# A stage's first layer norm moved into the stage before it, and two weight blocks quantised ahead of the first statistics

### What does this kernel compute?

```python
def _layernorm(x, axis=-1, eps=1e-5):
    m = jnp.mean(x, axis=axis, keepdims=True)
    v = jnp.var(x, axis=axis, keepdims=True)
    return (x - m) / jnp.sqrt(v + eps)

def _absmean_core(W):                       # ternary weights
    gamma = jnp.mean(jnp.abs(W)) + EPS
    Ws = W / gamma
    Wq = jnp.sign(Ws) * jnp.minimum(jnp.round(jnp.abs(Ws)), 1.0)
    return (Wq, gamma)

# second block, W_fc (4096, 1024), W_proj (1024, 4096)
h = jnp.einsum('btd,hd->bth', x, absmean(W_fc))
h = jax.nn.gelu(h, approximate=False)
h = layernorm(h, ln_w, ln_b)
return jnp.einsum('bth,dh->btd', h, absmean(W_proj))

# third block, 16 heads of 64: causal softmax attention; its projections
q_BSHK = jnp.einsum('BSE,EHK->BSHK', x_BSE, w_q)
k_BMHK = jnp.einsum('BSE,EHK->BSHK', x_BSE, w_k)
v_BMHK = jnp.einsum('BSE,EHK->BSHK', x_BSE, w_v)

x = L0_attn_x                               # (16, 2048, 1024) float32
x = x + _layernorm(_L0_attn_ref(_layernorm(x, axis=-1), ...), axis=-1)   # x1
x = x + _layernorm(_L0_ffn_ref(_layernorm(x, axis=-1), ...), axis=-1)    # x2
x = x + _layernorm(_L1_attn_ref(_layernorm(x, axis=-1), ...), axis=-1)
x = x + _layernorm(_L1_ffn_ref(_layernorm(x, axis=-1), ...), axis=-1)
```

### Which lines change?

The tensors and semaphores are rearranged so that the layer norm of the projection stage's tile 0 is done by the feed-forward stage, as if it were a ninth tile of its own (index 8): the sync engine loads tile 0 of x2 into the feed-forward input buffer 0, ScalarE casts and squares it, TensorE sums it after the second output chunk of the last tile, and VectorE normalises it into a buffer that both stages share. The projection stage then begins with the key projection of tile 0. The feed-forward stage's end no longer waits for the store of its last tile of x2; the projection stage waits for it where it first writes over the store's source (the cast of tile 1), and where it loads that tile (tile 7). The projection stage loads its input tiles 1 and 2 at once when it begins. At the beginning of the feed-forward stage VectorE quantises weight blocks 0 and 1 before it takes up the statistics of tile 0, not after the layer norm.

```diff
@@ phase2
     xin = [dr["p2_xin0"], x1in]
+    xln = dr["p3_xln0"]
...
-    xln = A.alloc("p2_xln", 128, EC * TT, BF16)
...
-    d_st = [sem(f"p2_x2_stored{i}") for i in range(2)]
+    d_st = [sem("p2_x2_stored0"), dr["p2_x2_stored1"]]
...
+        def next_stage_x_in():
+            e.wait_ge(d_st[0], 16 * (NT // 2))
+            e.dma_start(out=v3(xin[0]), in_=chunk_view(dr["x2"], 0, 0, TT)).then_inc(d_x[0], 16)
...
-        e.wait_ge(d_st[0], 16 * (NT // 2))
-        e.dma_start(out=v3(dr["p3_xin0"]),
-                    in_=chunk_view(dr["x2"], 0, 0, TT)).then_inc(dr["p3_xin0_in"], 16)
+        next_stage_x_in()
...
@@ phase2, gpsimd
-        for b in range(2):
-            e.wait_ge(d_st[b], 16 * (NT // 2))
+        e.wait_ge(d_st[0], 16 * (NT // 2))
@@ phase2, vector
+        quant(0)
+        quant(1)
         e.wait_ge(s1mm, 1)
         variance(sm, sq, var1, v1)
         e.wait_ge(d_x[0], 16)
         ln1(0)
-        quant(0)
-        quant(1)
...
-            if i + 1 < NT:
-                e.wait_ge(s1mm, i + 2)
-                variance(sm, sq, var1, v1)
-                e.wait_ge(d_x[(i + 1) % 2], 16 * ((i + 1) // 2 + 1))
-                ln1(i + 1)
+            e.wait_ge(s1mm, i + 2)
+            variance(sm, sq, var1, v1)
+            e.wait_ge(d_x[(i + 1) % 2], 16 * ((i + 1) // 2 + 1))
+            ln1(i + 1)
             proj_out(i)
@@ phase2, scalar
-            if i + 1 < NT:
-                e.wait_ge(d_x[(i + 1) % 2], 16 * ((i + 1) // 2 + 1))
-                for c in range(0, EC, 2):
-                    cast_in(i + 1, c)
-                rstd(var1, v1, i + 2, rs1, r1)
+            e.wait_ge(d_x[(i + 1) % 2], 16 * ((i + 1) // 2 + 1))
+            for c in range(0, EC, 2):
+                cast_in(i + 1, c)
+            rstd(var1, v1, i + 2, rs1, r1)
@@ phase2, tensor
-                if dc == 1 and i + 1 < NT:
+                if dc == 1:
                     ln1_sums(i + 1)
@@ phase3
-    xin = [dr["p3_xin0"], A.alloc("p3_xin1", 128, EC * TT, F32)]
-    xln = [A.alloc(f"p3_xln{i}", 128, EC * TT, BF16) for i in range(2)]
+    xin = [dr["p2_xin0"], A.alloc("p3_xin1", 128, EC * TT, F32)]
+    xln = [dr["p3_xln0"], A.alloc("p3_xln1", 128, EC * TT, BF16)]
...
@@ phase3, sync
-            if i >= 2:
-                e.wait_ge(xcast, i - 1)
-                e.wait_ge(xl, i - 1)
+            if i >= 3:
+                e.wait_ge(xcast, i - 2)
+                e.wait_ge(xl, i - 2)
+            if i == NT - 1:
+                e.wait_ge(d_last, 16 * (NT // 2))
             e.dma_start(out=v3(xin[i % 2]),
                         in_=chunk_view(dr["x2"], s, tt * TT, TT)).then_inc(d_x[i % 2], 16)
@@ phase3, vector
         def cast_in(i):
-            e.wait_ge(d_x[i % 2], 16 * (i // 2 + 1))
-            if i > 0:
-                e.wait_ge(smm, i)
+            e.wait_ge(d_x[i % 2], 16 * ((i + 1) // 2))
+            if i == 1:
+                e.wait_ge(d_last, 16 * (NT // 2))
+            else:
+                e.wait_ge(smm, i - 1)
...
-        cast_in(0)
-        variance(0)
-        ln_apply(0)
         for i in range(NT):
@@ phase3, scalar
-        rstd(0)
         for i in range(NT):
@@ phase3, tensor
-        sums(0)
         for i in range(NT):
             if i == 0:
                 e.wait_ge(d_w[0], 16)
-            e.wait_ge(xl, i + 1)
+            if i > 0:
+                e.wait_ge(xl, i)
```

More of the change, by code:

```diff
@@ L731, in phase2 @@
     wpq = A.alloc("p2_wpq", 128, HC * D, FP8)
+    A.off += 8192
     lnw = A.alloc("p2_lnw", 128, HC, F32)
@@ L841, in sync @@
             x_in(i)
-        e.wait_ge(d_st[0], 16 * (NT // 2))
-        e.dma_start(out=v3(dr["p3_xin0"]),
-                    in_=chunk_view(dr["x2"], 0, 0, TT)).then_inc(dr["p3_xin0_in"], 16)
+        next_stage_x_in()
         for b in range(2):
             e.wait_ge(d_w[b], 128)
-            e.wait_ge(d_x[b], 16 * (NT // 2))
+            e.wait_ge(d_x[b], 16 * (NT // 2 + 1 - b))
     def gpsimd(e):
@@ L1119, in ln3_sums @@
             e.wait_ge(zcast, EC * (i + 1))
-            if i + 1 < NT:
-                e.wait_ge(xl, i + 2)
+            e.wait_ge(xl, i + 2)
             sums(s3mm)
@@ L1232, in phase3 @@
     d_w = [dr["p3_wk_in"], dr["p3_wq_in"], sem("p3_wv_in")]
-    d_x = [dr["p3_xin0_in"], sem("p3_x_in1")]
-    sems += d_w[0:2] + d_x[0:1]
+    d_x = [sem(f"p3_x_in{i}") for i in range(2)]
+    d_last = dr["p2_x2_stored1"]
+    sems += d_w[0:2] + [d_last]
     d_q = [sem(f"p3_q_stored{i}") for i in range(2)]
@@ L1287, in sync @@
         for b in range(2):
-            e.wait_ge(d_x[b], 16 * (NT // 2))
+            e.wait_ge(d_x[b], 16 * (NT // 2 - 1 + b))
     def gpsimd(e):
@@ L1346, in variance @@
         def variance(i):
-            e.wait_ge(smm, i + 1)
+            e.wait_ge(smm, i)
             e.tensor_copy(out=var[:, :], in_=sm[:, :])
@@ L1355, in ln_apply @@
         def ln_apply(i):
-            e.wait_ge(rr, i + 1)
+            e.wait_ge(rr, i)
             if i >= 2:
@@ L1423, in rstd @@
         def rstd(i):
-            e.wait_ge(vs, i + 1)
-            if i > 0:
-                e.wait_ge(xl, i)
+            e.wait_ge(vs, i)
+            if i > 1:
+                e.wait_ge(xl, i - 1)
             e.activation(out=rs[:, :], in_=var[:, :], func=AF.Ln, bias=eps[:, 0:1])
@@ L1459, in sums @@
         def sums(i):
-            e.wait_ge(xcast, i + 1)
-            if i > 0:
-                e.wait_ge(xl, i)
+            e.wait_ge(xcast, i)
+            if i > 1:
+                e.wait_ge(xl, i - 1)
             for bank, src in ((sm, xb), (sq, sqx)):
@@ L2184, in build_nc @@
     for name, at, cols, dt in (("p2_xin0", 0, 4096, F32), ("p2_wst0", 16384, 4096, F32),
-                               ("p2_wst1", 32768, 4096, F32), ("p3_xin0", 0, 4096, F32),
+                               ("p2_wst1", 32768, 4096, F32),
                                ("p3_wk", 49152, EC * D, BF16), ("p3_wq", 65536, EC * D, BF16)):
@@ L2188, in build_nc @@
         dr[name + "_in"] = nc.alloc_semaphore(name + "_in")
+    dr["p3_xln0"] = nc.alloc_sbuf_tensor_at("p3_xln0", [128, 4096], BF16, offset=base + 114688)
+    dr["p2_x2_stored1"] = nc.alloc_semaphore("p2_x2_stored1")
     phase1(nc, dr, pb)
```

### What does the profiler show before the change?

How to read it: one execution, slowest core, us unless ns; L and a number is a source line. 1 busy time by engine, 2 the same in 40 slices (tenths; PEclk the granted TensorE clock), 3 DMA queues, 4 the chain that set the end, 5 groups by cost and what they waited for, 6 DMA issues and landing times. The chain is left out here.

```text
span 3813.7 us, 49372 instructions; the slowest of 8 cores (3788.9 to 3813.7 us)
## 1 busy us (share of the span) xinstructions
PE 3090.7 (81%) x16964; PEld 1636.1 (43%) x16964; DVE 2220.8 (58%) x2678; ACT 1833.5 (48%) x2443; POOL 135.0 (4%) x150
## 2 busy tenths in 40 slices
PE   1777787775559999999999399994788987788884
PEld 1666676664224444444444144442333333333331
DVE  2899999995784454354534555644554426544535
ACT  3677777775212333333232122224566764567770
POOL 0000000000000000000000011111000000000000
PEclk7888988887769999999999799995898987889997
DMA  9555565635450110011013333327021222221211
GB/s 199 111 107 101 108 122 111 122 62 131 131 202 1 45 45 34 12 45 45 1 45 89 88 114 112 103 78 225 25 73 31 73 62 93 68 73 30 76 40 44
DMA packets 160544, 312.58 MB, mean 82 GB/s; under 512 B 9264, under 2 KB 85328, under 8 KB 160304
## 3 DMA queue, kind: packets, MB, share of 16 engines
q0 software_dynamic: 60896, 124.20, 14.3%
q1 hardware_dynamic: 90192, 151.66, 13.5%
q10 hardware_dynamic: 9216, 33.56, 2.9%
HBM read 248.31 MB, written 96.73 MB: 90 GB/s over the span
## 5 line engine op out<-in xcount | busy, mean ns | idle before, releaser
L1943 ACT ACTIVATE p_pt<-pd 128x1024 bf16<-128x1024 f32 (+1 forms) x640 | 551.0, 894 | 357.0 <-PE pd L1999 191.1
L1999 PE MATMUL pd<-p_q,p_k 65*128 65x512 bf16 (+3 forms) x1280 | 395.1, 380 | 139.3 <-ACT p_pt L1943 89.9
L1149 PE MATMUL pd<-p_xln,p_wfq 128*128 128x512 bf16 x2048 | 465.3, 382 | 20.9 <-DVE p_wfq L902 20.9
L1170 PE MATMUL pd<-p_hb,p_wpq 128*128 128x512 bf16 x2048 | 452.7, 383 | 27.5 <-DVE p_wpq L902 19.6
L2018 PE MATMUL pd<-p_pt,p_vse 128*128 128x512 bf16 (+3 forms) x1280 | 375.2, 378 | 21.1 <-ACT p_pt L1943 7.6
L1170 PEld LDWEIGHTS pd<-p_hb,p_wpq 128*128 128x128 fp8e4 x2048 | 201.1, 98 | 276.3 <-issue 40.6
L1062 ACT ACTIVATE p_hb<-pd 128x512 bf16<-128x512 f32 x256 | 150.2, 597 | 345.8 <-PE pd L1149 345.5
L1149 PEld LDWEIGHTS pd<-p_xln,p_wfq 128*128 128x128 fp8e4 x2048 | 201.6, 98 | 266.8 <-issue 28.5
L652 PE MATMUL pd<-p_xk,p_wk 128*128 128x256 bf16 x1024 | 147.5, 314 | 187.3 <-DVE p_xk L362 175.4
L1999 PEld LDWEIGHTS pd<-p_q,p_k 65*128 65x128 bf16 x1280 | 121.0, 104 | 343.9 <-issue 278.6
L1828 DVE TENSOR_TENSOR p_ot<-pd,p_rc 64x512 bf16<-64x512 f32 x128 | 88.0, 688 | 280.0 <-ACT p_rc L1953 278.1
(11 more groups left out here) (266 smaller groups left out, 5102.1 us busy)
## 6 DMA issues: line engine op xcount, KB each, us to landing
p_xin<-x SPq DMA_DIRECT2D x16, 2048.0 KB, 8.0
p_xin<-x SPq DMA_DIRECT2D x16, 1024.0 KB
p_w_abs<-WfcT ACTq DMA_DIRECT2D x32, 512.0 KB, 4.9
x<-x SPq DMA_DIRECT2D x16, 1024.0 KB, 16.6
x<-p_o_scaled POOLq DMA_DIRECT2D x32, 512.0 KB, 8.7
p_w_abs<-WprT ACTq DMA_DIRECT2D x32, 512.0 KB, 4.0
p_wst<-WfcT SPq DMA_DIRECT2D x8, 2048.0 KB, 9.0
p_wst<-WprT SPq DMA_DIRECT2D x8, 2048.0 KB, 8.2
```

The costliest lines, as they stand in the source:

```text
L1149: ins = e.matmul(ring[c % 4][:, :], wfq[:, ec * HFF + c * 128: ec * HFF + c * 128 + 128], xln[:, ec * TT:(ec + 1) * TT], start=(ec == 0), ...
L1170: ins = e.matmul(ring[dc % 4][:, :], wpq[:, hc * D + dc * 128: hc * D + dc * 128 + 128], hb[:, hc * TT:(hc + 1) * TT], start=(hc == 0), st ...
L1943: e.activation(out=ptb[G % 4][:, 0:w], in_=sc[G % 2][:, 0:w], func=AF.Exp).then_inc(pex, 1)
L1999: ins = e.matmul(sc[G % 2][:, c0:c0 + w], kst[k % 3][0:65, km * 128:(km + 1) * 128], qst[k % 4][0:65, q0:q0 + w], start=True, stop=(g >= 2))
```

### How fast was the old version?

| | before |
|---|---|
| median of 2 runs | 3810.62 us (3807.92 to 3813.32) |
| profiled execution | 3815.2 us; span of its slowest core 3813.7 us |
| spans of the 8 cores | 3788.9 to 3813.7 us |
| mean granted TensorE clock by core | 0.894 to 0.901 |
| TensorE matmuls busy | 3090.7 us (81%) |
| VectorE busy | 2220.8 us (58%) |
| ScalarE busy | 1833.5 us (48%) |
| GpSimd busy | 135.0 us (4%) |

### What was expected?

The prediction took VectorE's chain to set the first feed-forward tile's end and the projection's start to wait on store, constants and layer norm; 11 us (opening) + 27 (seam) = 38 us, 1.0%, giving 3773 us, range 3761 to 3787.

### Faster or slower?

Run time went down by 0.95%.

| | before | changed |
|---|---|---|
| median, runs timed side by side | 3823.74 us (26 runs, 3807.92 to 4240.79) | 3818.29 us (27 runs, 3771.41 to 4205.51) |
| ratio changed to before | | 0.9905, 95% interval 0.988 to 0.9929 |
| profiled execution, spans of the 8 cores | 3788.9 to 3813.7 us | 3755.3 to 3774.9 us |
| mean of the 8 spans | 3803.5 us | 3765.8 us |
| mean granted TensorE clock by core | 0.894 to 0.901 | 0.899 to 0.905 |

By the ratio the change takes off 0.95%, which is 36 us of 3810.62; the mean core span fell by 37.7 us.

What follows compares the result with a forecast made beforehand.

Steps and rivals of the forecast that it cites:

- the seam: From feed-forward to projection stage: projection starts 31.7 us earlier, less 4.9 us for the ninth tile, leaving 27 us.
- the opening: Start of the feed-forward stage: blocks 0 and 1 quantised in VectorE's idle time gain 11 us of 17.
- The ninth tile: Added to the feed-forward stage: 16 sum matmuls, 3.5 us, and a stall with issue delay, 1.4: 4.9 us back.
- The wait for the last store: End of the feed-forward stage: without this wait the barrier costs some 2 us after the store's issue.
- no new wait: Projection stage's opening: last store and tile 1's load should land within the first key projections, so nothing was counted.
- their collision: Projection stage's opening: transfers in flight collide, first projection tile stalls over 40 us, giving 3820 us; chance of slower 0.01.
- the two blocks fill the 14.29 us of idle time: Feed-forward opening: quantising two blocks takes about 14 us, so moved ahead they just fill VectorE's idle time.
- the third block's load has landed: Feed-forward opening: block 2 can begin about 17 us earlier, its load long landed; before, it waited 2.78 us.
- VectorE is the chain of the first tile: First feed-forward tile: VectorE is nearly always busy until the last block, so its chain sets the tile's end.
- the wait for the first GELU outputs: First feed-forward tile: VectorE must wait as TensorE starts at half clock, so 11 us of the 17 count.
- The level: Whole kernel: a stated time of 3773 us, range 3761 to 3787, after a gain of 38 us.
- Nothing behind the seam changed: Stages behind the seam: they only shift, with no gain or loss of their own counted.

### Why was the prediction right in the change's size, and which steps failed?

The prediction was that quantising the two blocks first gives 11 us, that the seam from the feed-forward to the projection stage gives 27, and that the kernel goes from 3810.62 to 3773 us, between 3761 and 3787. The difference of 38 us was met: the ratio 0.9905 (0.988 to 0.9929) is 36 us, and the mean core span fell by 37.7 us. The stated time was not met: the median is 3818.29 us. And two of the terms were wrong in size, the opening by 2.5 us too small and the seam by 5 us too large, so the close sum is in part luck.

**The main cause of the gain is the projection stage's opening.** Before, that stage filled its constants and then cast, summed and normalised tile 0, with TensorE waiting: 32.6 us from its first instruction to its first key projection. With that layer norm done inside the feed-forward stage's last tile it is 7.4 us, which is the constants alone. This 25.3 us is two thirds of the gain. Inside the last feed-forward tile the extra layer norm is nearly free, as ScalarE and VectorE do it under the second matmul: the stretch from the second tile's statistics to the last store grew by 3.8 us. With only the seam changed the mean core span fell by 21.4 us (ratio 0.9957, 0.9941 to 0.9972).

**The ninth tile: right, a little too dear.** The prediction counted 3.5 us for the 16 sum matmuls, and 1.4 us for the stall behind the layer norm, 4.9 us; measured 3.8.

**The wait for the last store: wrong, and the largest miss.** The prediction took the semaphore wait away from the end of the feed-forward stage and concluded that the projection stage would open some 2 us after the store's 0.90 us issue, about 6.5 us sooner. It opened 9.0 us behind the start of the issue, where it had been 9.5. With the wait put back into the changed kernel it was 9.4. The step that failed is that the semaphore wait alone held the stage's end. Every engine executes a DRAIN at the end of the program's block, and GpSimd's does not end before GpSimd's own store has landed: it took 7.5 to 8.6 us in the changed kernel, ending 0.4 to 0.5 us after the landing, and 0.87 us in the kernel before, where the wait came first. The stage opens 1.5 to 1.6 us after the landing without the wait, and 2.0 to 2.1 us after it with the wait; that difference is all that the wait cost. With the same store issued by the sync engine, the sync engine's DRAIN took 0.09 to 0.13 us with the store in flight, and the stage opened 1.6 us behind the issue. So the seam gave 22 us and not 27: 25.3 for the layer norm and 0.5 for the wait, less 3.8.

What the row of GpSimd's store shows is 0.90 us, and the store is far from done then. The Trainium skill, Perfetto Trace Analysis, section "Summary: the profiler window per engine type", says that for such a software-generated DMA the profile's window ends with the generation of the descriptors and hides the movement of the data; this trace agrees, with 0.90 us in the row and 7.9 us to landing.

**Even without that hold the gain would not have come.** With the store issued by the sync engine the projection stage did open 7.4 us sooner than in the changed kernel. But the prediction also counted no new wait when the last store, two input tiles and the value weights are in flight together, and named their collision as the way to a slower kernel. In that run they were in flight together, and the wait appeared: tile 1 was ready 26.6 us after its load was issued (core 7), TensorE stood still for 7.66 us, the first projection tile grew from 51.3 to 59.7 us, and the kernel was no faster (ratio 0.9902, 0.9874 to 0.9931). The stall is far from the 40 us that the prediction asked for a slower kernel. In the changed kernel GpSimd's hold lets the store land first, so tile 1 comes after 15.5 us (core 1), before the key projection ends. Holding back tile 2's load as well left the first tile at 58.3 us, so tile 2 is not the main culprit. The last store is the likelier one: issued by the sync engine it lies in the same queue as the input tiles, and 8.3 us after the issue of tile 1's load that queue had moved 0.45 MB of the tiles (core 7), against 1.48 MB in the changed kernel (core 1). Whether the load stood behind the store or shared the DMA engines with it stays open. The Trainium skill, DMA: Bandwidth & Descriptors, section "Queues, rings and completion order", says that each DMA engine takes turns between the queues that have work for it, packet by packet. That fits the rest of tile 1's way, from the store's landing to the tile's (core 7, 2136.4 to 2155.3 us), in which the sync engine's queue moved 1.89 MB and GpSimd's 1.87 MB; but no run leaves the value weights out.

**The opening: right in mechanism, too small.** That the two blocks fill the 14.29 us of idle time, that the third block's load has landed by then, and that VectorE is the chain of the first tile all held: the second tile's statistics came 13.5 us earlier, and with this part alone the mean core span fell by 13.8 us. The term was put at 11 us because the wait for the first GELU outputs was overestimated: of the 17 us by which the third block can begin earlier it took off 6, for a TensorE that starts at half clock. TensorE lost only about 2.2 us to the half clock in its first 48 matmuls, and VectorE's wait was 1.96 us (core 1; 1.3 to 2.1 on the eight cores). The Trainium skill, TensorE: Matmul & The Clock Gate, section "Wait — 56ns, not 53.3ns?", gives a distance of 426.7 ns between matmuls of 512 columns at 1.2 GHz and 215.7 ns at 2.4 GHz; this trace agrees, with weight loads 0.43 us apart at the start of the first key projection and 27.79 us for 128 matmuls in the feed-forward stage.

**The level: wrong, and the step that put the stated time out of its range.** The range from 3761 to 3787 us was laid about 3810.62 less 38, and 3810.62 was the median of two executions of the kernel before, 3807.92 and 3813.32. The prediction put at nothing that other executions of the same kernel take far longer. Timed beside the changed kernel, the kernel before had 13 of its 26 executions between 3807.92 and 3818.95 us and the others between 3828.53 and 4240.79, which gives a median of 3823.74. The changed kernel had 12 of its 27 between 3771.41 and 3780.98 us and the others between 3811.59 and 4205.51, which gives 3818.29. So the time stated was missed by 45 us though the difference was right: 13 us are the level of the kernel before, and some 32 come from the two medians, which fall at the edge of the dense group and differ by only 5.4 us, where the middles of the groups lie 39 us apart. The dense group of the changed kernel lies within the stated range. That the share of long executions is no property of the change is suggested by the kernel before itself, which had a median of 3935.34 us over 14 executions in another session, with six of them between 3811 and 3817; what decides the share no run shows.

**Nothing behind the seam changed.** From the first key projection to the end it is 1623.2 us before and 1622.3 after, as predicted. The first tile of it grew from 50.6 to 51.3 us. The 1.3 us before the feed-forward stage, where no instruction differs, are taken for the scatter of executions.

### What carries over to other kernels?

Where a stage begins with a chain across all engines before its first large matmul, do that chain under the matmuls of the stage before: here 25.3 us of waiting became 3.8 us of work. Before pricing a removed wait, look for what else ends at the same moment (the store landed 1.5 us before the stage opened), read the rows of the instructions at the block's end (here a DRAIN of 8.28 us), and test with the transfer moved to another queue, not only with the wait removed. When an earlier start puts more transfers in flight together, price the load that is needed first: here it gave back all of the 7.4 us by which the stage opened sooner.

### What did the runs show of the hardware that was not expected?

GpSimd's DRAIN at the end of the block lasts until its own transfers have landed, even with no semaphore wait for them in the program. With a store of 2 MB in flight it took 7.5 to 8.6 us on the eight cores, with 7.1 to 8.2 us from issue to landing, and 8.6 to 9.8 us from issue to the next stage. In the kernel whose last store the sync engine issues, GpSimd's last transfers are the loads of the key and query weights; there its DRAIN took 28.8 us on core 7, from 2041.8 us to 0.4 us after the landing of the second, and 26.9 to 29.5 us over the cores. The sync engine's DRAIN does not wait: 0.09 to 0.13 us with its store in flight, 1.6 to 1.7 us from issue to the next stage, and 7.4 to 9.5 us to landing. The barrier with the clearing of semaphores costs therefore no more than 1.7 us here.
